# Linear attention: segment 1's query and key projections ahead of the first score, parts written one by one, ternary factors later

## The chip, the cores and the metric

The kernel runs on one core of a Trainium2 chip, as one launch. The metric is device time in microseconds (us). The core's engines run their own instruction streams and meet at semaphores: TensorE (PE in the profile; PEld are its weight loads), VectorE (DVE), ScalarE (ACT), GpSimd (POOL), and SyncE (SP), which here issues all DMAs.

## The reference

Four layers follow each other on an input of 4 x 1024 tokens of width 256: linear attention with decay, a gated MLP with ternary weights, softmax attention with rotary positions, and a second ternary MLP. Each is added to its input and layer-normalised. The change lies in the first. Cut to what matters:

```
def _L0_attn_ref(x, slope_rate, W_qkvu, W_out):          # BLOCK = 32, 16 heads of 16
    qkvu = x @ W_qkvu.T
    q, k, v, u = jnp.split(qkvu, 4, axis=-1)
    q = _silu(to_heads(q)); k = _silu(to_heads(k)); v = to_heads(v)
    def step(kv, inp):
        qi, ki, vi = inp
        qkv_none_diag = jnp.einsum('bhmd,bhde->bhme', qi * q_decay, kv)
        qk = jnp.einsum('bhmd,bhsd->bhms', qi, ki) * diag_decay
        qkv_diag = jnp.einsum('bhms,bhse->bhme', qk, vi)
        kv_new = block_decay * kv + jnp.einsum('bhsd,bhse->bhde', ki * k_decay, vi)
        return (kv_new, qkv_none_diag + qkv_diag)
    ...
    o = o * jax.lax.rsqrt(jnp.mean(o * o, axis=-1, keepdims=True) + EPS)
    return (u * o) @ W_out.T
```

The ternary weights of the following MLP are rounded to -1, 0 or 1 times the mean magnitude of their group of 64:

```
scale = jnp.clip(jnp.mean(jnp.abs(w_g), axis=-1, keepdims=True), 1e-08, None)
q = jnp.clip(jnp.round(w_g / scale), -1, 1)
```

## The kernel before

The 4096 tokens are eight segments of 512 (`SEGS`, `T`), each of four chunks of 128 (`GRP`); blocks of the recurrence are 128 tokens wide here instead of 32. Two segments make a sequence.

`linear_steps()` writes one list of steps by hand, and each engine's function (`linear_pe`, `linear_act`, `linear_dve`, `linear_pool`, `linear_sp`) walks through that same list and issues its own part of each step. So a step's place in the list is its place in all five streams. The kinds of step that matter:

- `("qk", s, blk)`: a query or key projection of segment s. There are four, in the order q half 0, k half 0, q half 1, k half 1. TensorE multiplies (L549), ScalarE applies SiLU (L652) and copies the hi part in bf16 (L655), GpSimd subtracts it (L789, `rest`). The rest of the same block is the step `("qk_rest", s, blk)`, which `work()` lays behind the next piece: ScalarE copies the mid part (L659), GpSimd subtracts again and writes the lo part (L794). So each value is held as three bf16 parts (`L.parts`, four buffers). SyncE writes the three parts to DRAM (L846, `parts_dram`), 128 KB each.
- `("fetch", s, half)`: SyncE waits for the writes of q and k of this half, and from segment 1 on for the last score of the previous segment in this half, and reads them back as two stacks, `q_stack` and `k_stack`, of 48 + 32 + 16 rows (L864, six DMAs, 1.5 MB). In them the products of parts of different order lie along the contraction.
- `("score", s, half, c, par)`: four matmuls of the stacks (L579) for four heads of a chunk, which VectorE multiplies by the decay (L732, `scored`). `("weigh", ...)`: TensorE multiplies `scored` by the values (L597), for every second one also `qT` by the carried state (L593). There are 16 score and weigh steps in a segment; scores run two ahead of the weighing, in three PSUM banks.
- `u`, `v`, `state`: gate and value projections, and the state carried on; on GpSimd the state's decay and sum (L810, L813).
- `gate`, `meansq`, `root`, `y`, `ln`: what makes the output of the segment before and its layer norm.
- `("quant", c, phase)`: the ternary weights of the next layer in 12 chunks, four entries for each, of which one is taken at every even score position from segment 1 on. `("quant_end",)` follows: GpSimd reduces the highest scale over all partitions (L481, `top_scale`), and VectorE works out four small factors from it (L486 to L494).

Segment s's attention carries the projections of segment s + 1 between its scores; before the step `main` only segment 0 is projected. `load_xT` (L823) brings the input of a segment two ahead, after the last value step of the segment that held its buffer; `load_x` (L826) brings the residual input. The MLP begins after the last `y`, at 335 us.

All DMAs of this stage go out through SyncE, one after the other, and SyncE's waits for semaphores stand in the same stream.

Of the kernel before, what the change touches and what calls it, by code (L numbers as in the profile page):

```python
# [5 lines left out]
F32 = mybir.dt.float32  # L6
# [128 lines left out]
def linear_steps():  # L135

    steps, rest = [], []

    def projections(s):
        for blk in (0, KB, 1, KB + 1):  # L140
            yield [("qk", s, blk)]
        yield [("u", s, 0)]
        yield [("u", s, 1), ("decay_q", s)]
        for i in range(GRP):
            yield [("v", s, i)]
        yield [("state", s, i) for i in range(GRP) if (s * GRP + i) % TB != TB - 1]

    def outputs(s):
        yield [("ln", s - 1)] * (s > 0) + [("root", s)]
        for i in range(GRP):  # L150
            yield [("y", s, i)]

    def work(piece):
        left = rest[:]
        rest.clear()
        steps.extend(piece)
        rest.extend(("qk_rest", *step[1:]) for step in piece if step[0] == "qk")
        steps.extend(left)

    for n, piece in enumerate(projections(0)):  # L160
        work(piece)
        if n in (2, 4):
            steps.append(("fetch", 0, n // 2 - 1))
    quant = [[("quant", c, phase) for phase in phases] for c in range(12) for phases in (("wb", "mag"), ("sum",), ("gate",), ("sign", "add"))]
    quant.append([("quant_end",)])
    steps.append(("main",))
    pending = []
    for s in range(SEGS):
        proj = list(projections(s + 1)) if s + 1 < SEGS else []
        outs = list(outputs(s - 1)) if s else []  # L170
        pieces = proj[:3] or [[], [], []]
        proj = proj[3:]
        for k in range(5):
            pieces += outs[k:k + 1] + proj[k:k + 1]
        pieces += proj[5:]
        pairs = [(half, c, par) for half in range(KB) for c in range(GRP) for par in range(2)]
        steps += [("score", s, *pairs[0]), ("score", s, *pairs[1])]
        for n, (half, c, par) in enumerate(pairs):
            if n + 2 < len(pairs):
                steps.append(("score", s, *pairs[n + 2]))  # L180
            work(pieces.pop(0) if pieces else [])
            steps.append(("weigh", s, half, c, par))
            if (c, par) == (0, 1):
                steps += pending
                pending = []
                if s and half == 0:
                    pending = [("meansq", s - 1)]
            elif n == 2:
                steps += pending
                pending = []  # L190
            if s and n % 2 == 0 and quant:
                steps += quant.pop(0)
            if (c, par) == (GRP - 1, 1):
                pending = [("gate", s, half)]
                if s + 1 < SEGS:
                    steps.append(("fetch", s + 1, half))
    steps += pending + [("meansq", SEGS - 1)]
    for piece in outputs(SEGS - 1):
        steps += piece
    for phases in quant:  # L200
        steps += phases
    return steps
# [15 lines left out]
def program(nc, x_d, xT_d, slope_rows_d, slope_heads_d, w_qkvu_d, w_out_d, w_gu_d, w_proj0_d,  # L218
            w_qkv_d, b_qk_d, b_v_d, w_o_d, b_o_d, w_fc_d, w_proj1_d, const_d, rows_d, out_d):
    with ExitStack() as whole:  # L220
# [14 lines left out]
        ident = const[:, C_ID:C_ID + P]  # L235
        group_ones = sb("group_ones", [P, P], BF16)
        ln_eps = sb("ln_eps", [P, 1], F32)
        act_spare = sb("act_spare", [P, 1], F32)
        power = sb("minus_half", [P, TB], F32)
        attn_eps = sb("attn_eps", [P, 1], F32)  # L240
        x = sb("x", [P, NT, D], F32)
# [379 lines left out]
        def linear_act(act):  # L621
            e = act.e
            act.wait_ge("eps_set", 3)
            e.activation(act_spare[:, :], ln_eps[:, :], ACT.Exp)
            act.wait_ge("const_in", 16)
            act.wait_ge("lin_slopes", 2)
            for half in range(KB):
# [9 lines left out]
            act.wait_ge("lin_karg", 1)  # L637
            e.activation(L.k_decay[:, :], L.k_arg[:, :], ACT.Exp).then_inc(signals["lin_tables"], 1)
            e.activation(group_ones[:, :], const[:, C_GRP:C_GRP + P], ACT.Copy).then_inc(signals["lin_ones"], 1)
            act.wait_ge("zero_v", 1)  # L640
            for kind, *a in lin.steps:
                if kind == "qk":
# [48 lines left out]
        def linear_dve(dve):  # L691
# [14 lines left out]
            for kind, *a in lin.steps:  # L706
# [33 lines left out]
                elif kind == "meansq":  # L740
                    s, = a
                    dve.wait_ge("m_sum", s + 1)
                    dve.wait_ge("rms_root", s)
                    e.transpose(L.msq[:, :], bank[lin_ring.bank("meansq", s)][:, 0:P]).then_inc(signals["o_meansq"], 1)
                elif kind == "ln":
                    s, = a
                    ln_apply(dve, s, s % 2, s * GRP, GRP)
                elif kind == "root":
                    s, = a
                    dve.wait_ge("rms_root", s + 1)  # L750
                    dve.wait_ge("y_added", GRP * (s - 1))
                    e.reciprocal(L.inv[:, s % 2, :], L.root[:, s % 2, :]).then_inc(signals["rms_inv"], 1)
                    dve.wait_ge("rms_inv", s + 1)
                    dve.wait_ge(f"x_in{s * GRP // TB}", 16)
                elif kind == "y":
                    s, i = a
                    n = lin.nth("y", s, i)
                    xt = x[:, s * GRP + i, :]
                    dve.wait_ge("y_sum", n + 1)
                    e.scalar_tensor_tensor(out=xt, in0=bank[lin_ring.bank("y", s, i)][:, 0:D], scalar=L.inv[:, s % 2, i:i + 1], in1=xt,  # L760
                                           op0=ALU.mult, op1=ALU.add).then_inc(signals["y_added"], 1)
                    dve.wait_ge("y_added", n + 1)
                    ln_stats(dve, 0, s % 2, i, s * GRP + i, ln_free(0, s))
                elif kind == "quant":
                    c, phase = a
                    if phase == "sum":
                        out = bank[lin_ring.bank("quant", c, phase)]
                        dve.wait_ge("tq_sum", c + 1)
                        quant_dve(dve, 0, L.tq, c, phase, out).then_inc(signals["tq_scale"], 1)
                    else:  # L770
                        quant_dve(dve, 0, L.tq, c, phase, None)
                elif kind == "quant_end":
                    quant_end_dve(dve, 0)

        def linear_pool(pool):
# [43 lines left out]
        def linear_sp(sp):  # L819
# [17 lines left out]
            quant_sp(sp, 0, L.tq, 0)  # L837
            e.dma_start(L.w_out[:, :, :], w_out_d.rearrange("(k p) n -> p k n", p=P)).then_inc(signals["w_out_in"], 16)
            for kind, *a in lin.steps:
                if kind == "qk_rest":  # L840
                    s, blk = a
                    n = lin.nth("qk_rest", s, blk)
                    sp.wait_ge("qk_lo", n + 1)
                    for c in range(PARTS):
                        at = c if blk < KB else PARTS - 1 - c
                        e.dma_start(part_d[0][s, blk, at].rearrange("d h t -> h d t"), L.parts[:, n % 4, c, :]).then_inc(signals[f"lin_part{n % 4}"], 16)  # L846
                elif kind == "v":
# [636 lines left out]
        def rotary_act(act):  # L1484
            e = act.e
            for kind, *a in rot_steps:
# [16 lines left out]
                                 ACT.Copy).then_inc(signals["rq_hi"], 1)  # L1503
                elif kind == "ln_before":
                    ln_root(act, 1, (SEGS - 1) % 2, (SEGS - 1) * GRP, GRP, ln_free(1, SEGS - 1))
                    e.activation(act_spare[:, :], ln_eps[:, :], ACT.Exp)
            act.wait_ge("rq_rot", NT)

        def rotary_dve(dve):
# [504 lines left out]
```

## Time and profile before

| | us |
|---|---|
| Runs (three) | 1286.26 median, 1286.01 to 1289.6 |
| The profiled execution | 1284.96 |
| Its span, first to last instruction | 1283.1 |
| TensorE busy | 1182.1 (92% of the span) |
| ScalarE busy | 908.5 (71%) |
| VectorE busy | 708.6 (55%) |
| GpSimd busy | 429.2 (33%) |
| Mean granted TensorE clock | 0.977 of full speed |

The linear attention takes the first 335 us; the softmax attention later in the kernel is held by ScalarE's exponentials. First scores of segments 0 to 7 start at 37.6, 75.6, 113.5, 149.6, 188.2, 224.4, 261.9 and 297.4 us. A row of a timeline gives the start and the duration, the engine and line, output and inputs, and in brackets how long the engine was idle before it and what released it. A matmul of f32 operands is recorded more than once per instruction, which is why a projection of two matmuls stands as x4.

### The profile page before, as it was taken

The page shows a single profiled execution, that of the slowest core. Times are in us where ns is not written, and L with a number is a line of the kernel's source. Part 1 is how long each engine was busy: PE and PEld are TensorE (multiplying, and loading weights), DVE is VectorE, ACT ScalarE, POOL GpSimd, SP SyncE. Part 2 cuts the span into 40 slices and gives each one's busy share as a digit, 9 for nine tenths or more (in the row PEclk, how much of TensorE's full clock was granted, in tenths as well). Part 3 has the DMA queues.
Part 4 walks back from the last instruction along what each step waited for, and adds up shares of the span by engine and source line. Part 5 has one row for each costly group of instructions (what it writes and reads, how often), then busy time and mean ns, then how long its engine had stood idle before and what let it go on. Part 6 is the DMA issues. An engine that isn't in the chain of part 4 may idle for free.

```text
span 1283.1 us, 21968 instructions
## 1 busy us (share of the span) xinstructions
PE 1182.1 (92%) x8248; PEld 556.7 (43%) x8248; DVE 708.6 (55%) x1421; ACT 908.5 (71%) x1317; POOL 429.2 (33%) x408
## 2 busy tenths in 40 slices
PE   6879899997899799899889999999999999989997
PEld 3445555555456466666511112222222222256665
DVE  3347788776689888788721212323222321376776
ACT  5334234441487777333389999999999999988884
POOL 4435555662153444355560000001000100055542
PEclk9889999997999999999989999999999999999999
DMA  5897876863100000033211111011011000000001
GB/s 154 198 185 157 171 187 149 193 143 72 50 1 2 1 1 2 4 98 116 67 37 37 49 38 34 26 33 34 26 33 34 26 26 26 1 1 18 34 34 50
DMA packets 51527, 81.61 MB, mean 64 GB/s; under 512 B 6988, under 2 KB 36428, under 8 KB 48332
## 3 DMA queue, kind: packets, MB, share of 16 engines
q1 hardware_dynamic: 51416, 80.15, 25.5%
q8 instruction: 67, 1.10, 0.4%
q14 instruction: 44, 0.36, 0.1%
HBM read 54.96 MB, written 25.17 MB: 62 GB/s over the span
## 4 chain that ended last, share of the span: by engine, by line
PE 40%; ACT 19%; issue 14%; DVE 2%; POOL 0%; ACTq 0%; DVEq 0%; POOLq 0%
ACT prob L1789 17%; PE psum L973 8%; PE psum L1464 4%; PE psum L1288 4%; PE psum L993 4%; PE psum L1257 4%; PE psum L1770 3%; PE psum L1759 2%; PE psum L1467 2%; PE psum L1731 2%; PE psum L1480 1%; PE psum L1267 1%; PE psum L615 1%; DVE x L396 1%; PE psum L1454 1%
## 5 line engine op out<-in xcount | busy, mean ns | idle before, releaser
L1789 ACT ACTIVATE prob<-psum 128x1024 f32<-128x1024 f32 x512 | 472.2, 1224 | 6.9 <-PE psum L1759 4.1
L1770 PE MATMUL psum<-prob,v_all 128*32 128x512 f32 x2048 | 274.8, 608 | 0.0
L1759 PE MATMUL psum<-q_stack,k_stack 51*128 51x512 f16 x1024 | 187.8, 389 | 25.0 <-issue 3.0
L1759 PEld LDWEIGHTS psum<-q_stack,k_stack 51*128 51x128 f16 x1024 | 45.1, 93 | 296.2 <-ACT prob L1789 279.3
L1805 DVE STREAM_TRANSPOSE turned<-psum 128x512 f32<-128x512 f32 x32 | 22.9, 717 | 237.7 <-PE psum L1770 237.7
L973 PE MATMUL psum<-xT,w_first 128*128 128x512 f16 x512 | 121.6, 383 | 9.1 <-ACT gate L1014 4.9
L1183 POOL TENSOR_TENSOR total<-total,square_h 128x512 f32<-128x512 f32 x56 | 82.3, 1469 | 121.8 <-ACT square_h L1034 112.6
L549 PE MATMUL psum<-xT,w_qkvu 128*128 128x512 f32 x192 | 96.9, 634 | 9.1 <-DMA w_qkvu<-in_w_qkvu 9.1
L474 POOL TENSOR_TENSOR tq_diff<-tq_mag,tq_raw 128x512 f32<-128x512 bf16 x8 | 9.3, 1165 | 279.2 <-DVE tq_mag L461 279.2
L732 DVE TENSOR_TENSOR scored<-psum,decay 128x512 f32<-128x512 f32 x128 | 85.3, 680 | 29.5 <-PE psum L579 29.3
L1388 POOL TENSOR_TENSOR hidden<-gate 128x512 f32<-128x512 f32 x64 | 74.3, 1160 | 77.2 <-ACT gate L1309 70.9
L973 PEld LDWEIGHTS psum<-xT,w_first 128*128 128x128 bf16 x512 | 49.9, 99 | 60.5 <-issue 5.5
L1770 PEld LDWEIGHTS psum<-prob,v_all 128*32 128x32 f32 x2048 | 40.8, 108 | 72.6 <-issue 71.4
L597 PE MATMUL psum<-scored,v_pad 128*32 128x128 f32 x1024 | 55.5, 291 | 15.8 <-DVE scored L732 15.8
L1738 DVE TENSOR_TENSOR x<-psum,x 128x256 f32<-128x256 f32 x32 | 13.5, 423 | 100.5 <-PE psum L1731 100.4
L1554 POOL TENSOR_TENSOR prob<-prob,const 128x512 f32<-128x512 f32 x32 | 52.5, 1640 | 48.3 <-DVE prob L1518 48.3
L1288 PE MATMUL psum<-w_second,hidden_parts 128*128 128x256 bf16 x512 | 65.2, 273 | 0.9 <-DVE hidden_parts L1355 0.8
L1257 PE MATMUL psum<-xT,w_first 128*128 128x512 f16 x256 | 65.7, 381 | 0.3 <-DVE xT L1347 0.3
L579 PE MATMUL psum<-q_stack,k_stack 96*128 96x128 bf16 x512 | 50.4, 229 | 15.8 <-DMA k_stack<-parts_dram 15.8
L993 PE MATMUL psum<-w_second,hidden_parts 128*128 128x256 bf16 x512 | 64.7, 272 | 0.0
L1464 PE MATMUL psum<-prob 128*128 128x512 f32 x128 | 61.3, 602 | 0.3 <-ACT prob L1492 0.3
L1014 ACT ACTIVATE gate<-psum 128x512 f32<-128x512 f32 x64 | 38.1, 595 | 30.6 <-PE psum L973 29.9
(181 smaller groups left out, 1999.5 us busy)
## 6 DMA issues: line engine op xcount, KB each, us to landing
parts_dram<-parts SPq DMA_DIRECT2D x96, 128.0 KB
parts_dram<-parts SPq DMA_DIRECT2D x32, 256.0 KB, 3.0
q_stack<-parts_dram SPq DMA_DIRECT2D x16, 384.0 KB, 6.0
k_stack<-parts_dram SPq DMA_DIRECT2D x16, 384.0 KB, 6.9
q_stack<-parts_dram SPq DMA_DIRECT2D x96, 64.0 KB, 2.1
k_stack<-parts_dram SPq DMA_DIRECT2D x96, 64.0 KB, 2.1
xT<-in_xT SPq DMA_DIRECT2D x8, 512.0 KB, 4.8
q_stack<-parts_dram SPq DMA_DIRECT2D x16, 256.0 KB, 7.7
```

What stands on the lines that cost most here:

```text
L549: m = e.matmul(out, L.w_qkvu[:, k, col:col + P], L.xT[:, s % 2, k, :], start=k == 0, stop=k == KB - 1, skip_group_check=True)
L732: e.tensor_tensor(L.scored[:, n % 3, :].rearrange("p (h t) -> p h t", h=HU), bank[n % 3].rearrange("p (h t) -> p h t", h=HU), L.decay[:, a ...
L973: m = e.matmul(out, M.w_in[:, k, col:col + P], M.xT[:, g % 2, part, k, :], start=first, stop=last, skip_group_check=True)
L993: m = e.matmul(bank[5 + at % 2][:, 0:D], M.parts[:, g % SLOTS, part, hb, n * P:(n + 1) * P], w_proj[:, hb, :], start=first, stop=last, ski ...
L1183: e.tensor_tensor(M.total[:, g % 2, :], M.total[:, g % 2, :], M.square[:, b % HRING, :], ALU.add).then_inc(signals["mh_total"], 1)
L1257: m = e.matmul(bank[b % 3], M.w_in[:, k, hb * P:(hb + 1) * P], M.xT[:, g % 2, part, k, :], start=k == 0 and part == 0, stop=k == KB - 1 an ...
L1288: m = e.matmul(bank[5 + at % 2][:, 0:D], M.parts[:, g % SLOTS, part, hb, n * P:(n + 1) * P], w_proj[:, hb, :], start=hb == 0 and part == 0 ...
L1388: e.tensor_tensor(M.hidden[:, b % HRING, :], gate, gate, ALU.mult).then_inc(signals["re_h"], 1)
L1464: m = e.matmul(bank[p], R.xT[:, s, k, :], R.w_qkv[:, k, 0:QK], start=k == 0, stop=k == KB - 1, skip_group_check=True)
L1759: m = e.matmul(pairs[r][:, h * N:(h + 1) * N], A.k_stack[head_rows(h), s, pair, kb * P:(kb + 1) * P], A.q_stack[head_rows(h), s, pair, th ...
L1770: m = e.matmul(out_bank(n)[j * HP:(j + 1) * HP, :], v_all[:, b * TB + kb, unit * HU + j, :], A.prob[:, n % 3 * 2 + j // 2, j % 2 * N:(j % ...
L1789: e.activation(A.prob[:, buf, :], pairs[k % 3][:, :], ACT.Exp, scale=SCORE_SCALE).then_inc(signals["a_exp"], 1)
```

## The change

Three things, and one that goes with them.

1. Segment 1's four query and key projections are issued before the step `main`, thus before the first score, instead of between the scores of segment 0. Segment 0's first fetch stands one projection later in the list (behind the fourth instead of the third).
2. SyncE writes each of a block's three parts at its own signal: the hi part in the step `qk` (signal `qk_hi`), mid and lo in `qk_rest` (`qk_mid`, `qk_lo`). Before, all three waited for the lo part. This holds for all segments.
3. `quant_end` is followed by four empty entries, and VectorE's factors by a step of their own, `quant_factors`. GpSimd's reduction stays in `quant_end`.
4. ScalarE runs a SiLU on a spare element before its first wait for a projection; the load of the table stands ahead of that.

```
-        if n in (2, 4):
-            steps.append(("fetch", 0, n // 2 - 1))
+        if n in (3, 4):
+            steps.append(("fetch", 0, n - 3))
+    ahead = list(projections(1))
+    for piece in ahead[:2 * KB]:
+        work(piece)
...
-    quant.append([("quant_end",)])
+    quant += [[("quant_end",)], [], [], [], [], [("quant_factors",)]]
...
-        proj = list(projections(s + 1)) if s + 1 < SEGS else []
+        proj = (list(projections(s + 1)) if s else ahead[2 * KB:]) if s + 1 < SEGS else []
...
+            e.activation(act_spare[:, 1:2], ln_eps[:, :], ACT.Silu)
             act.wait_ge("zero_v", 1)
...
-                elif kind == "quant_end":
+                elif kind == "quant_factors":
                     quant_end_dve(dve, 0)
...
-                if kind == "qk_rest":
+                if kind in ("qk", "qk_rest"):
                     s, blk = a
-                    n = lin.nth("qk_rest", s, blk)
-                    sp.wait_ge("qk_lo", n + 1)
-                    for c in range(PARTS):
+                    n = lin.nth("qk", s, blk)
+                    for c, ready in ((0, "qk_hi"),) if kind == "qk" else ((1, "qk_mid"), (2, "qk_lo")):
+                        sp.wait_ge(ready, n + 1)
                         at = c if blk < KB else PARTS - 1 - c
```

TensorE, around the first score (L579 before, L582 after; `lin_stack0` is the signal of segment 0's fetch of half 0). Before:

```order
L569 MATMUL psum<-v_pad,k_dec 128x128 [waits kv_masked]
L569 MATMUL psum<-v_pad,k_dec 128x128
L579 MATMUL psum<-q_stack,k_stack 128x128 [waits lin_stack0,lin_ones]
L579 MATMUL psum<-q_stack,k_stack 128x128 x11
L549 MATMUL psum<-xT,w_qkvu 128x512 [waits xt_in1,kv_masked]
L549 MATMUL psum<-xT,w_qkvu 128x512
L597 MATMUL psum<-scored,v_pad 32x128 [waits s_decayed,zero_v]
L597 MATMUL psum<-scored,v_pad 32x128 x3
```

Now:

```order
L572 MATMUL psum<-v_pad,k_dec 128x128 [waits kv_masked]
L572 MATMUL psum<-v_pad,k_dec 128x128
L552 MATMUL psum<-xT,w_qkvu 128x512 [waits xt_in1,kv_masked]
L552 MATMUL psum<-xT,w_qkvu 128x512
L552 MATMUL psum<-xT,w_qkvu 128x512 [waits kv_masked]
L552 MATMUL psum<-xT,w_qkvu 128x512
L552 MATMUL psum<-xT,w_qkvu 128x512 [waits kv_masked]
L552 MATMUL psum<-xT,w_qkvu 128x512
L552 MATMUL psum<-xT,w_qkvu 128x512 [waits qk_silu]
L552 MATMUL psum<-xT,w_qkvu 128x512
L582 MATMUL psum<-q_stack,k_stack 128x128 [waits lin_stack0,lin_ones]
L582 MATMUL psum<-q_stack,k_stack 128x128 x11
```

All four projections of segment 1 now stand between the states of segment 0 and its first score; the gate projections of segment 1 take their places behind it.

SyncE, from its first part write to the second fetch (`lin_part0` to `lin_part3` are the signals of the four part buffers). Before:

```order
L846 DMA parts_dram<-parts 8x16x512 [waits qk_lo]
L846 DMA parts_dram<-parts 8x16x512 x2
L846 DMA parts_dram<-parts 8x16x512 [waits qk_lo]
L846 DMA parts_dram<-parts 8x16x512 x2
L864 DMA q_stack<-parts_dram 48x4096 [waits lin_part1,lin_part0]
...
L846 DMA parts_dram<-parts 8x16x512 [waits qk_lo]
L846 DMA parts_dram<-parts 8x16x512 x2
L846 DMA parts_dram<-parts 8x16x512 [waits qk_lo]
L846 DMA parts_dram<-parts 8x16x512 x2
L864 DMA q_stack<-parts_dram 48x4096 [waits lin_part3,lin_part2]
```

Now:

```order
L850 DMA parts_dram<-parts 8x16x512 [waits qk_hi] x2
L850 DMA parts_dram<-parts 8x16x512 [waits qk_mid]
L850 DMA parts_dram<-parts 8x16x512 [waits qk_lo]
...
L850 DMA parts_dram<-parts 8x16x512 [waits qk_hi]
L850 DMA parts_dram<-parts 8x16x512 [waits qk_mid]
L850 DMA parts_dram<-parts 8x16x512 [waits qk_lo]
L868 DMA q_stack<-parts_dram 48x4096 [waits lin_part1,lin_part0]
...
L850 DMA parts_dram<-parts 8x16x512 [waits qk_mid]
L850 DMA parts_dram<-parts 8x16x512 [waits qk_lo]
L868 DMA q_stack<-parts_dram 48x4096 [waits lin_part3,lin_part2]
```

Ten writes stand before the first fetch and two behind it, where there were six and six. Further on, the load of xT for segment 3 stands before the first fetch of segment 1 instead of behind it.

VectorE, at the start of segment 7 and in its second half. Before:

```order
L732 TENSOR_TENSOR scored<-psum,decay 128x512 [waits o_sum,s_sum] x3
L486 RECIPROCAL one_by_z<-top_scale 128x1 [waits tq_all]
L488 TENSOR_SCALAR in_factor<-one_by_z 128x1 [waits tq_z]
L489 SCALAR_TENSOR_TENSOR h_factor<-one_by_z 128x1
L492 TENSOR_TENSOR rms_eps<-h_factor 128x1 [waits tq_h]
L494 TENSOR_SCALAR rms_eps<-rms_eps 128x1 [waits tq_eps]
L732 TENSOR_TENSOR scored<-psum,decay 128x512 [waits o_sum,s_sum]
L739 TENSOR_TENSOR uT<-uT,psum 128x512 [waits o_square]
```

Now:

```order
L736 TENSOR_TENSOR scored<-psum,decay 128x512 [waits o_sum,s_sum] x4
L743 TENSOR_TENSOR uT<-uT,psum 128x512 [waits o_square]
...
L743 TENSOR_TENSOR uT<-uT,psum 128x512 [waits u_set,o_square]
L736 TENSOR_TENSOR scored<-psum,decay 128x512 [waits o_sum,s_sum]
L489 RECIPROCAL one_by_z<-top_scale 128x1 [waits tq_all]
L491 TENSOR_SCALAR in_factor<-one_by_z 128x1 [waits tq_z]
L492 SCALAR_TENSOR_TENSOR h_factor<-one_by_z 128x1
L495 TENSOR_TENSOR rms_eps<-h_factor 128x1 [waits tq_h]
L497 TENSOR_SCALAR rms_eps<-rms_eps 128x1 [waits tq_eps]
L736 TENSOR_TENSOR scored<-psum,decay 128x512 [waits o_sum,s_sum] x3
```

The five small instructions have moved from score position 0 to position 10 of segment 7.

## Rows read from the trace of the kernel before

**Rows 1.** The page: busy times by engine, and the group of score matmuls.
```profile
PE 1182.1 (92%) x8248; PEld 556.7 (43%) x8248; DVE 708.6 (55%) x1421; ACT 908.5 (71%) x1317; POOL 429.2 (33%) x408
...
L579 PE MATMUL psum<-q_stack,k_stack 96*128 96x128 bf16 x512 | 50.4, 229 | 15.8 <-DMA k_stack<-parts_dram 15.8
```
**Rows 2.** Timeline of TensorE, segments 0 to 2: start, duration, instructions, idle before.
```profile
37.61 1.44 PE L579 MATMUL psum<-q_stack,k_stack 96*128 96x128 bf16 x12 [8.23 <-DMA k_stack<-parts_dram]
38.85 2.99 PE L549 MATMUL psum<-xT,w_qkvu 128*128 128x512 f32 x4
42.35 1.94 PE L549 MATMUL psum<-xT,w_qkvu 128*128 128x512 f32 x4
...
67.42 0.64 PE L597 MATMUL psum<-scored,v_pad 128*32 128x128 f32 x16
75.62 1.46 PE L579 MATMUL psum<-q_stack,k_stack 96*128 96x128 bf16 x12 [7.56 <-DMA k_stack<-parts_dram]
76.88 3.73 PE L549 MATMUL psum<-xT,w_qkvu 128*128 128x512 f32 x4
...
113.48 0.84 PE L579 MATMUL psum<-q_stack,k_stack 96*128 96x128 bf16 x12
```
**Rows 3.** Timeline of SyncE's issues, 25 to 101 us: start, time on SyncE.
```profile
25.98 0.35 SPq L864 DMA_DIRECT2D q_stack<-parts_dram  x1
...
40.97 0.31 SPq L864 DMA_DIRECT2D q_stack<-parts_dram  x1
...
43.19 0.42 SPq L864 DMA_DIRECT2D k_stack<-parts_dram  x1
...
44.12 0.58 SPq L823 DMA_DIRECT2D xT<-in_xT  x1
48.02 11.62 SPq L846 DMA_DIRECT2D parts_dram<-parts  x12
61.48 0.33 SPq L864 DMA_DIRECT2D q_stack<-parts_dram  x1
...
64.18 0.42 SPq L823 DMA_DIRECT2D xT<-in_xT  x1
...
100.84 0.59 SPq L864 DMA_DIRECT2D k_stack<-parts_dram  x1
```
**Rows 4.** Issues with us to landing, for those at 43.19, 44.12 and 100.84.
```profile
k_stack<-parts_dram SPq DMA_DIRECT2D x1, 128.0 KB, 9.4
...
xT<-in_xT SPq DMA_DIRECT2D x1, 512.0 KB, 13.3
...
k_stack<-parts_dram SPq DMA_DIRECT2D x1, 128.0 KB, 10.4
```
**Rows 5.** Timeline of ScalarE and GpSimd before the first fetch.
```profile
12.98 1.28 ACT L652 ACT_TABLE_LOAD   x1 [2.71 <-PE psum L549]
...
22.76 2.27 POOL L794 TENSOR_TENSOR parts<-rest,parts 128x512 bf16<-128x512 f32 x2
```
**Rows 6.** Timeline of segment 7's start, all engines.
```profile
302.02 0.65 PE L597 MATMUL psum<-scored,v_pad 128*32 128x128 f32 x8 [3.54 <-DVE scored L732]
...
309.49 0.38 POOL L481 PARTITION_ALL_REDUCE top_scale<-peak  x1 [5.53 <-issue]
309.90 0.17 DVE L486 RECIPROCAL one_by_z<-top_scale 128x1 f32<-128x1 f32 x1 [6.75 <-POOL top_scale L481]
...
311.38 0.65 PE L597 MATMUL psum<-scored,v_pad 128*32 128x128 f32 x8 [4.53 <-DVE scored L732]
```
**Rows 7.** Windows: us, busy PE, PEld, DVE, ACT, POOL, then PEclk, DMA share, GB/s.
```profile
313.00:314.00 1.00, 1.00 (x4) 0.82 (x3) 0.96 (x4) 0.07 (x1) 0.00 (x0) 0.50 0.00 0
...
317.00:318.00 1.00, 1.00 (x11) 0.24 (x11) 0.58 (x2) 0.00 (x0) 0.00 (x0) 0.78 0.00 0
```
**Rows 8.** Chain that ended last, two output projections of segment 6.
```profile
312.57 1.81 PE psum L615 x4
...
318.35 0.92 PE psum L615 x4
```

More of the change, by code:

```diff
@@ L237, in program @@
         ln_eps = sb("ln_eps", [P, 1], F32)
-        act_spare = sb("act_spare", [P, 1], F32)
+        act_spare = sb("act_spare", [P, 3], F32)
         power = sb("minus_half", [P, TB], F32)
@@ L623, in linear_act @@
             act.wait_ge("eps_set", 3)
-            e.activation(act_spare[:, :], ln_eps[:, :], ACT.Exp)
+            e.activation(act_spare[:, 2:3], ln_eps[:, :], ACT.Exp)
             act.wait_ge("const_in", 16)
@@ L1505, in rotary_act @@
                     ln_root(act, 1, (SEGS - 1) % 2, (SEGS - 1) * GRP, GRP, ln_free(1, SEGS - 1))
-                    e.activation(act_spare[:, :], ln_eps[:, :], ACT.Exp)
+                    e.activation(act_spare[:, 0:1], ln_eps[:, :], ACT.Exp)
             act.wait_ge("rq_rot", NT)
```

## The prediction

> **What bounds the kernel now.** I read the page first. TensorE is busy for 92% of the span, and of its idle time at the score matmuls (L579) 15.8 us is put down to `k_stack`, the stack that a DMA brings [rows 1]. Only two waits make that up, and TensorE's timeline shows both in the linear attention stage, ahead of the first score of segment 0 (8.23 us, until 37.61) and of segment 1 (7.56 us, until 75.62) [rows 2]. The change works on exactly these, and on a third wait 230 us later. The question for each is what ends last there.
>
> For the first two I went from TensorE to SyncE's timeline and then to the issues with their times to landing. One chain runs through them. The fetch of segment 0, half 0 (six DMAs) is issued from 25.98 and has landed when the score starts, at 37.6. Then the six part writes queued behind it land, and SyncE, which waits for them, issues the fetch of half 1 at 40.97; it has landed at 43.19 + 9.4 = 52.6. Load `x` and load `xT` follow (xT: 44.12 + 13.3 = 57.4), then the twelve writes of segment 1 and the fetch of its half 0, issued from 61.48 and landed when the score starts, at 75.6 [rows 2 to 4]. From 40.97 to 75.6 something of that queue is always moving: the writes had been issued by 59.64 but stood behind xT. So the second wait is a full queue, not a late projection. That is what I build the first term on.
>
> The third wait: VectorE sits 6.7 us before `one_by_z` because GpSimd's `partition_all_reduce` only ends at 309.87, and TensorE idles 4.53 us until the next `scored` is there (311.38) [rows 6]. Here an instruction, not work, holds VectorE.
>
> **Part 1: segment 1's projections ahead of the first score.** Four projections of two matmuls each (four records each in the trace) leave segment 0's attention and go into the first idle stretch. One costs 1.94 us, the first of them 2.99 at the lower clock [rows 2]. Four are 7.8 us in a hole of 8.2. TensorE's work before it ended at 29.4, 0.4 of it now earlier for ScalarE's sake, so the first score starts at about 29.0 + 7.8 = 36.8 against 37.61, and the attention of segment 0 (37.61 to 68.06) shrinks from 30.45 us by 2.99 + 3 x 1.94 = 8.8 and by the 0.6 us that twelve scores cost at the lower clock (1.44 against 0.84), to 21.0. It ends at 57.8 instead of 68.06. On TensorE that is 10 us. But none of it is worth anything by itself, for segment 1's first score waits for the queue. TensorE will wait there from 57.8 on, some 16 us instead of 7.56.
>
> What moves the queue, step by step:
> - The ACT table load of 1.28 us at 12.98 goes under the wait for the first matmul (2.71 us) [rows 5]. ScalarE's first part is ready 1.3 us earlier; GpSimd, which takes 1.16 us for each of eight subtractions and is then nearly full, ends the third block's last part about 0.7 us earlier: 22.76 + 1.16 - 0.7 = 23.2.
> - The parts written as ready: fetch 0 stood behind six writes, now behind ten, the last of them the third block's lo part. One write takes SyncE 0.6 us. Fetch 0 goes out at 24.1 instead of 25.98. It takes 11.6 us (25.98 to 37.6); with a write still in the rings I give it 0.5 us more: landed at 36.2.
> - Behind it two writes are left instead of six. The six took 37.6 to 40.97, so two take 1.2: fetch 1 goes out at 37.4 instead of 40.97, **3.6 us earlier**.
> - From there the queue carries the same bytes, and takes 40.97 to 75.6 = 34.6 us; but the load of xT for segment 3, which stood behind the fetch of segment 1 (64.18 after 61.48), now stands before it, as segment 1's value steps come in segment 0's first half. It is 512 KB; x and xT, 1.5 MB together, took 52.6 to 57.4, so a third of 4.8 us is 1.6, and I take 1.9, since the fetch is then itself behind it. 37.4 + 34.6 + 1.9 = 73.9.
>
> So the first score of segment 1 comes at 73.9 instead of 75.6: **-1.7 us**. Bounds: if the earlier parts bring nothing, fetch 1 is still 2.2 earlier by the four writes fewer, and with xT at twice its share (3.2) the score comes 1.0 later; if xT is absorbed and the half microsecond isn't lost, 4.1 earlier. I stay near the middle because each link is a row. Beside it the fetch of half 1 of segment 0 (landed 37.4 + 11.6 = 49.0) is needed by the ninth score group at about 50; were it late, it would only eat the wait of 16 us. ScalarE's hi part of segment 1's last block must wait until segment 0's last block has left its buffer, which stands behind fetch 0 (37.4); behind that instruction are the other parts and the eviction of u, which TensorE needs only from 39. Nothing.
>
> The low clock after the second wait (TensorE's first projection of segment 1 at 3.73 us against 1.94 [rows 2]) is there before and after. I take it as unchanged; a longer wait could shift it by 1 us either way.
>
> The Trainium skill, "DMA: Bandwidth & Descriptors", section on the anatomy of one DMA, gives a DMA about 2 us and its bytes at 436 GB/s. By it a fetch of 1.5 MB would be through in some 5.6 us, no queue would stand before segment 1, and the projections would be gained whole. The trace has 11.6 us for such a fetch with nothing before it (40.97 to 52.6) [rows 3, 4], so I go by the trace and keep the rule's case as a rival.
>
> **Part 2: the same split in segments 2 to 7.** Each hi part goes out before its block's lo part is ready. Bytes and count are unchanged: 96 writes. TensorE doesn't wait for the stack there (all of the 15.8 us lies in the two waits), so a fetch issued about 1 us earlier gives nothing: 0. It costs something only if the fetch comes later than its slack: segment 2's landed at 100.84 + 10.4 = 111.2 for a score at 113.48, 2.2 us [rows 2 to 4]. 0 to +2 per segment; I take 0.
>
> **Part 3: factors later.** GpSimd's reduction stays where it is; the five small VectorE instructions on its result come five even steps, ten score groups, later. GpSimd has nothing queued behind the reduction. By then it has been done for some 5 us, so VectorE waits for nothing; what they make is first needed in the MLP after 335. Gone are the 4.53 us of TensorE's wait. And more: TensorE has been at 0.50 since the 3.54 us wait before 302.02, and got back to full speed only in 317 to 318, six us after it went on at 311.38 [rows 6, 7]. Between 311.38 and 317.66 it did at half clock what at full takes 3.5 us (an output projection of four records: 1.81 against 0.92 [rows 8]). Without the second wait it is at work from 302.02 on and should be up at about 308. So up to 2.8 us more. VectorE is nearly full here too (0.96 busy in 313 to 314 [rows 7]), but without its wait it will have `scored`, `uT` and `scored` behind it already, three instructions of about 0.7. Bounds: -4.5 and -7.3, from which the five factors (0.73 us, at a place where VectorE is 0.6 to 0.9 us ahead of TensorE) may take up to 0.7. I take **-5.8**.
>
> **Sum.** -1.7 + 0 - 5.8 = -7.5. The profiled execution took 1284.96 us (span 1283.1 and 1.9 around it): 1277.5. The median of the runs is 1286.26, 1.3 higher, so for a median I say **1278.8 us**, 0.58% less. What a measurement can tell from no change is 0.3%, 3.9 us: 1282.4.
>
> **The rivals.**
> - *The queue takes the first term.* xT ahead of the fetch and ten writes before fetch 0 cost as much as the earlier issue brings. For it: the queue is full from 41 to 76. Against: two writes instead of six behind fetch 0 is a plain 2.2 us. -5.8: 1280.5. 15%.
> - *The queue gives more.* xT slips in without delaying the fetch: -3.6 - 5.8 = -9.4: 1276.9. 7%. And, if fetches were so short that TensorE went on without a wait at 57.8: -17.8 - 5.8 = -23.6: 1262.7. 2%, since two fetches in the trace took 11.6 us each. This last is the rival that the Trainium skill's figures for a DMA speak for.
> - *Half of part 3 only, and a late segment 1.* Clock stays low as long as before, the factors cost 0.7 (-3.8), and segment 1 comes 1 us later: -2.8: 1283.5. No change that can be measured. 10%.
> - *Slower.* The hi writes of segments 2 to 7 now go into the rings while the fetch of half 1 is landing, and one-part writes with a wait each delay the next fetch of half 0. It decides from the point where that fetch comes more than about 2 us later. Were it 4 us late in each of six segments, TensorE would wait 2 us at each first score, 12 in all, less 7.5: +4.5, 1290.8. For it: the slack is thin. Against: SyncE has only one write left, not three, when the last part is ready. 6%.
> - *The change doesn't do what it says:* the order shows that it does, and the factors can't meet an unfinished reduction.
>
> **How the numbers follow.** My forecast has 60%; with the cases above 100. 8 in 10 of it lies from 1275.5 to 1283.5: low end a full clock gain and a queue 1 us better, high end the case of no change. Faster: 60 + 15 + 9 less some tails, 80%. Within 0.3%: the fourth case and the tail of the first rival, 14%. Slower 6%.
>
> **What would show it.** TensorE's wait before segment 1's first score at about 16 us, ending at 73 to 75, and put down to `k_stack`; the first wait gone or under 1 us, no clock below 1.00 between 30 and 60; SyncE's fetches at about 24, 37 and 58; `one_by_z` with no wait for `top_scale`, TensorE's wait of 4.53 us gone, and full clock back before 310. Segment pitches of 36 to 38 us unchanged. I am wrong if segment 1 starts before 71 or after 76, if a DMA wait stands at segments 2 to 7, or if the stage after 300 shortens by less than 4 us.

## The result and the profile after

| | before | after |
|---|---|---|
| median of five timed executions, us | 1286.22 (1283.17 to 1289.6) | 1279.19 (1278.72 to 1281.1) |
| ratio, 95% interval | | 0.9948 (0.9935 to 0.996) |
| profiled execution, us (span) | 1284.96 (1283.1) | 1281.1 (1279.3) |
| first score of segment 1 | 75.62 | 76.24 |
| first score of segment 7 | 297.36 | 298.10 |
| first TensorE work of the MLP | 335.41 | 330.01 |
| from there to the end of the span | 947.7 | 949.3 |

The kernel is 7.0 us faster by its medians; 1278.8 was forecast. A second measurement of it gave a ratio of 0.9951 (0.9938 to 0.9964). In the pair of profiles the linear attention stage is 5.4 us shorter and what follows it 1.6 us longer. Over the thirteen profiles of this case, of eleven kernels, that last stretch took 946.9 to 949.9 us without an order, so the 1.6 us are not the change's.

The page of the kernel after: the engines' busy times, and the group of the score matmuls (L582, formerly L579), whose last column is the idle time before them.

```profile
PE 1175.0 (92%) x8228; PEld 554.6 (43%) x8248; DVE 709.2 (55%) x1421; ACT 908.9 (71%) x1318; POOL 429.4 (34%) x408
...
L582 PE MATMUL psum<-q_stack,k_stack 96*128 96x128 bf16 x512 | 49.4, 226 | 24.3 <-DMA k_stack<-parts_dram 18.1
```

TensorE waits longer for the stack than before, 18.1 against 15.8 us [rows 1], and the kernel is still faster. Its timeline (start, duration, line, operation, count, and in brackets the idle time before it and what ended it) shows where the 18.1 us lie:

```profile
29.30 7.03 PE L552 MATMUL psum<-xT,w_qkvu 128*128 128x512 f32 x16
...
37.41 0.83 PE L582 MATMUL psum<-q_stack,k_stack 96*128 96x128 bf16 x12 [1.07 <-DMA k_stack<-parts_dram]
38.08 1.94 PE L552 MATMUL psum<-xT,w_qkvu 128*128 128x512 f32 x4
...
58.57 0.65 PE L600 MATMUL psum<-scored,v_pad 128*32 128x128 f32 x16
...
76.24 1.46 PE L582 MATMUL psum<-q_stack,k_stack 96*128 96x128 bf16 x12 [17.02 <-DMA k_stack<-parts_dram]
77.49 3.73 PE L552 MATMUL psum<-xT,w_qkvu 128*128 128x512 f32 x4
...
114.17 0.84 PE L582 MATMUL psum<-q_stack,k_stack 96*128 96x128 bf16 x12
```

The four projections fill the hole at 29.30 in 7.03 us, the clock stays up (first scores 0.83 against 1.44, first projection 1.94 against 2.99 [rows 2]), and segment 0 is through at 59.2. Then TensorE stands for 17.02 us, and segment 1 starts no earlier: 76.24 against 75.62. In this pair of profiles all that TensorE gained in segment 0 went into this one wait. Its pitch to segment 2 is 37.93, as before (37.86).

SyncE's issues, same columns (a group's duration spans its waits):

```profile
14.46 10.14 SPq L850 DMA_DIRECT2D parts_dram<-parts  x10
24.72 0.38 SPq L868 DMA_DIRECT2D q_stack<-parts_dram  x1
...
27.46 1.21 SPq L850 DMA_DIRECT2D parts_dram<-parts  x2
38.46 0.31 SPq L868 DMA_DIRECT2D q_stack<-parts_dram  x1
...
41.98 0.42 SPq L830 DMA_DIRECT2D x<-in_x  x1
42.45 0.59 SPq L827 DMA_DIRECT2D xT<-in_xT  x1
43.08 14.43 SPq L850 DMA_DIRECT2D parts_dram<-parts  x12
57.55 0.48 SPq L827 DMA_DIRECT2D xT<-in_xT  x1
59.97 0.33 SPq L868 DMA_DIRECT2D q_stack<-parts_dram  x1
```

And the landing of segment 3's xT, from the view of the DMAs issued in 57.5 to 58 (size, median time to landing):

```profile
xT<-in_xT SPq DMA_DIRECT2D x1, 512.0 KB, 9.4
```

The queue's second fetch goes out at 38.46 instead of 40.97 [rows 3], with two writes behind fetch 0, as forecast. But xT, at 57.55, now stands ahead of segment 1's fetch, and lands at 57.55 + 9.4 = 66.95. The twelve writes ahead of it had landed by 63.5 (SyncE's fetch of half 1, which waits for the last of them, goes out at 63.60): some 3.4 us for the 512 KB, where 1.9 was forecast. From 62 to 76 all engines stand and the DMA engines are full (columns: the stretch and its length; busy us and instructions of TensorE, its weight loads, VectorE, ScalarE and GpSimd; granted clock, DMA share, GB/s):

```profile
62.00:76.00 14.00, 0.00 (x0) 0.00 (x0) 0.00 (x0) 0.00 (x0) 0.00 (x0) 0.51 1.02 178
```

The third wait, in segment 7, first from the timeline (TensorE's, GpSimd's and VectorE's rows), then two stretches of 1 us with the columns just named:

```profile
302.76 0.66 PE L600 MATMUL psum<-scored,v_pad 128*32 128x128 f32 x8 [3.54 <-DVE scored L736]
...
308.31 1.08 PE L618 MATMUL psum<-w_out,uT 128*128 128x256 f32 x4
...
310.42 0.38 POOL L484 PARTITION_ALL_REDUCE top_scale<-peak  x1 [5.71 <-issue]
...
318.99 0.15 DVE L489 RECIPROCAL one_by_z<-top_scale 128x1 f32<-128x1 f32 x1
```

```profile
307.00:308.00 1.00, 1.00 (x16) 0.53 (x12) 0.68 (x2) 0.30 (x1) 0.00 (x0) 0.52 0.00 0
308.00:309.00 1.00, 1.00 (x11) 0.87 (x8) 0.96 (x4) 0.00 (x0) 0.00 (x0) 1.00 0.02 8
```

The reduction ends at 310.80, still after 5.71 us of GpSimd's idle time, but VectorE comes to its result only at 318.99 and waits for nothing (6.75 us before [rows 6]). TensorE's wait of 4.53 us is gone, that of 3.54 before it is not. A small new one stands right behind the five factors, which VectorE ends at 319.78; neither profile of the old kernel (before, before again) has one there:

```profile
320.45 0.42 PE L600 MATMUL psum<-scored,v_pad 128*32 128x128 f32 x8 [0.57 <-DVE scored L736]
```

The clock is at 1.00 from 308 on, 5.2 us after TensorE went on at 302.76, where before it was still 0.78 in 317 to 318, 5.6 us and more after 311.38 [rows 6, 7]. From segment 7's first score to the MLP, before and after (columns as above):

```profile
297.36:335.41 38.05, 26.29 (x277) 17.72 (x273) 24.77 (x64) 4.16 (x8) 6.31 (x9) 0.78 0.12 23
```

```profile
298.10:330.01 31.91, 24.04 (x276) 16.01 (x273) 24.74 (x64) 4.16 (x8) 6.32 (x9) 0.89 0.15 28
```

TensorE does the same work in 2.2 us less (26.29 to 24.04), at a mean clock of 0.89 instead of 0.78, and idles 3.9 us less (11.76 to 7.87), which is the 4.53 us less the new 0.57. In the chain that ended last the MLP's first TensorE work (start, duration) stands here:

```profile
330.01 0.64 PE psum L962 x4
```

So this stretch is 6.1 us shorter.

### The profile page after: what moved, and what is told of

It reads as the page before. It is cut to its first block, busy times and chain, and to the rows that moved or that the text cites. A ratio compares the mean times of both kernels' runs of the same rounds, so it can differ in the third digit from the quotient of the medians.

```text
span 1279.3 us, 21949 instructions
## 1 busy us (share of the span) xinstructions
PE 1175.0 (92%) x8228; PEld 554.6 (43%) x8248; DVE 709.2 (55%) x1421; ACT 908.9 (71%) x1318; POOL 429.4 (34%) x408
## 4 chain that ended last, share of the span: by engine, by line
PE 49%; ACT 20%; issue 16%; DVE 7%; DMA 3%; POOL 3%; SPq 2%; ACTq 0%; DVEq 0%; POOLq 0%
ACT prob L1793 17%; PE psum L977 8%; PE psum L1292 4%; PE psum L552 4%; PE psum L1468 4%; PE psum L1261 4%; PE psum L997 4%; PE psum L1774 3%; PE psum L1763 2%; PE psum L1471 2%; PE psum L1735 2%; PE psum L600 2%; PE psum L582 2%; DVE scored L736 2%; DMA parts_dram<-parts 1%
## 5 line engine op out<-in xcount | busy, mean ns | idle before, releaser
L977 PE MATMUL psum<-xT,w_first 128*128 128x512 f16 x512 | 124.2, 389 | 8.1 <-ACT gate L1018 5.2
L582 PE MATMUL psum<-q_stack,k_stack 96*128 96x128 bf16 x512 | 49.4, 226 | 24.3 <-DMA k_stack<-parts_dram 18.1
L1261 PE MATMUL psum<-xT,w_first 128*128 128x512 f16 x256 | 66.1, 383 | 0.3 <-DVE xT L1351 0.3
```

Source lines behind the costliest of these rows:

```text
L977: m = e.matmul(out, M.w_in[:, k, col:col + P], M.xT[:, g % 2, part, k, :], start=first, stop=last, skip_group_check=True)
L1261: m = e.matmul(bank[b % 3], M.w_in[:, k, hb * P:(hb + 1) * P], M.xT[:, g % 2, part, k, :], start=k == 0 and part == 0, stop=k == KB - 1 an ...
```

## The experiments

Each result is the ratio to the old kernel, taken again beside it, with its 95% interval, then the new median in us. Old and new start below means: fetches and projections as before, or as after. "Issue" is SyncE's fetch of segment 0, half 1; "score" the first score of segment 1. The stretch between the two is the queue.

**The new kernel once more, and the old one.** No edit; two more profiles.

> The changed kernel once more, for the spread of segment 1's first score between executions (76.2 in its profile, 72.9 in that of the same stage with the factors at position 0) and for its ratio in a second set of runs. Chain of fetches: 72.9 to 76.3, mean 74.5; ratio 0.994 to 0.996.

> The kernel before once more, one profile: first score of segment 1 at 75.6 to 76.6.

After again:

```profile
37.82 0.31 SPq L868 DMA_DIRECT2D q_stack<-parts_dram  x1
```

```profile
76.13 1.46 PE L582 MATMUL psum<-q_stack,k_stack 96*128 96x128 bf16 x12 [16.88 <-DMA k_stack<-parts_dram]
```

Before again, one execution (1287.17 us), 41.58 for the issue and:

```profile
76.51 1.46 PE L579 MATMUL psum<-q_stack,k_stack 96*128 96x128 bf16 x12 [6.64 <-DMA k_stack<-parts_dram]
```

One pair of profiles cannot tell the first term's size: the same code moves by nearly a microsecond here. The queue takes 38.3 and 37.8 us in the new kernel, 34.7 and 34.9 in the old.

**e1: the factors alone.** Before, with this:

```
-    quant.append([("quant_end",)])
+    quant += [[("quant_end",)], [], [], [], [], [("quant_factors",)]]
...
-                elif kind == "quant_end":
+                elif kind == "quant_factors":
```

> The kernel before with the factors' step alone (position 10 of segment 7 instead of 0). Theory A (the whole gain of the change is the wait for GpSimd's reduction and the low clock after it): first score of segment 1 stays at 75.6 us, the MLP's first TensorE work comes at 329.3 instead of 335.4, ratio to before 0.9945 to 0.9955 (6 to 7 us). Theory B (the projections ahead of the first score bring 1 to 2 us of the medians' 7): ratio 0.996 (5 us).

0.9952 (0.9936 to 0.9967), 1280.52 against 1285.88. TensorE in segment 7:

```profile
303.20 0.65 PE L597 MATMUL psum<-scored,v_pad 128*32 128x128 f32 x8 [3.53 <-DVE scored L732]
...
308.76 1.08 PE L615 MATMUL psum<-w_out,uT 128*128 128x256 f32 x4
```

Segment 7 to the MLP takes 31.90, as in the new kernel. This one edit has an effect of the size of the whole change, 6.2 us (4 to 8), as its first theory said.

**e2: everything but the factors.** After, with that edit undone:

```
-    quant += [[("quant_end",)], [], [], [], [], [("quant_factors",)]]
+    quant.append([("quant_end",)])
```

> The changed kernel with the factors back at position 0: segment 1's projections ahead, parts written one by one, table ahead. Theory A: first score of segment 1 at 76.2, MLP at 336.0, ratio 1.0005 (0.6 us slower). Theory B: first score at 74, ratio 0.9987.

0.9995 (0.9985 to 1.0005), 1284.95. Its first score:

```profile
72.87 1.46 PE L582 MATMUL psum<-q_stack,k_stack 96*128 96x128 bf16 x12 [16.03 <-DMA k_stack<-parts_dram]
```

The profile has the first score 2.8 us early, because in that execution the fetch went out at 36.08, and its MLP starts at 333.05. The timed runs say no change: at most 1.9 us faster, at most 0.6 slower; the profiled execution (1281.73 us) was the fastest of the twelve, 3.2 us below their median, so its early score speaks for that execution more than for the kernel. The three profiles with the new start have the score at 76.24, 76.13 and 72.87; those with the old one at 75.62, 76.51 and 76.56 (e1). The issue is 4.0 us earlier on the mean (41.5 to 37.5), the queue takes 2.9 longer (34.7 to 37.6), and 1.15 us are left. All of this comes from e2's one profile: the two of the whole change have a mean of 76.19, the three with the old start 76.23. Neither of the two theories is settled by e2 alone.

**e3: segment 3's xT behind the fetch again.** After, with:

```
-                    if i == GRP - 1 and s + 2 < SEGS:
+                    if i == GRP - 1 and s + 2 < SEGS and s != 1:
...
+                    if not half and s == 1:
+                        sp.wait_ge("v_sum", GRP * 2)
+                        load_xT(3)
```

> The changed kernel with the load of xT for segment 3 (512 KB) behind segment 1's first fetch again, as before. Theory A (rings are served in order and full, so each transfer ahead of that fetch costs TensorE its own time): first score of segment 1 at 76.2 - 3.4 = 72.8, 3.4 us less than the changed kernel, ratio to before 0.992. Theory C (the fetch is late for another reason, the writes or its own six DMAs; the xT load only fills gaps): 75.5 to 76.2, ratio 0.9948 as the changed kernel.

0.9932 (0.9917 to 0.9946), 1276.15. Issue 37.43, and:

```profile
71.57 1.46 PE L582 MATMUL psum<-q_stack,k_stack 96*128 96x128 bf16 x12 [13.54 <-DMA k_stack<-parts_dram]
```

The queue is back at 34.1 us, and the early issue comes through, as the first theory had it (72.8) and not the second (75.5 or later). So the displaced xT is what ate the first term, some 3 us (37.6 to 34.1). This rests on more than one profile: where xT stands ahead of the fetch (after, after again, e2, e6) the queue takes 36.8 to 38.3 us, where it stands behind (before, before again, e1, e3, e5) 34.1 to 35.1. The MLP starts at 325.13, 4.9 us earlier than after; by the ratios e3 gains 2 us, within the noise of both.

**e4 and e8: x out of the queue's way too.** Segment 0's x (1 MB) also stood in it. e4 is e3 with x behind both fetches of segment 1; e8 puts x between the two, and xT behind the second. e8 against e3:

```
                     if not half and s == 1:
+                        load_x(0)
+                    if half and s == 1:
                         sp.wait_ge("v_sum", GRP * 2)
                         load_xT(3)
-                    if half and s == 0:
-                        load_x(0)
```

> As the run before, and the load of x (1 MB) for the first sequence behind both fetches of segment 1. Theory A: another 2.9 us, first score of segment 1 at 69.9, TensorE's wait there 10.7 us instead of 17.0, ratio to before 0.990; if x then comes late for segment 0's outputs, a wait of VectorE appears at about 88 and takes some of it back. Theory C: no further gain, 75.5 to 76.2.

> The changed kernel with x (1 MB) between the two fetches of segment 1 and xT for segment 3 (512 KB) behind both, so that x is there before segment 0's outputs need it. Theory A: first score of segment 1 at 70.5 as with both loads moved, segment 1's pitch back from 39.1 to 37.9 us, ratio to before 0.990. Rival: the pitch was long for another reason (the low clock), ratio 0.9915 as in the run with x last.

e4: 0.9914 (0.9897 to 0.9931), 1276.09; score 70.44. e8: 0.9902 (0.9885 to 0.992), 1273.71:

```profile
69.55 1.46 PE L582 MATMUL psum<-q_stack,k_stack 96*128 96x128 bf16 x12 [9.95 <-DMA k_stack<-parts_dram]
```

The queue takes 31.8 and 31.0 us. In e4 x lands only at 86.6, VectorE waits 1.83 us for it, and segment 1's pitch is 39.1 where it is 36.4 to 37.9 with x in its old place; a gain in front was partly given back behind. e8, with a pitch of 38.0, is the fastest of all kernels here: 5.5 us below the new kernel's first median, 6 us by the ratios (0.9902 against 0.9948), whose intervals don't meet.

**e5 and e6: which half of part 1.** e5 is before with only the writes split; e6 is after with these lines and the later factors undone, so only the projections ahead, with the table load that goes with them.

```
-                if kind == "qk_rest":
+                if kind in ("qk", "qk_rest"):
...
-                    for c in range(PARTS):
+                    for c, ready in ((0, "qk_hi"),) if kind == "qk" else ((1, "qk_mid"), (2, "qk_lo")):
+                        sp.wait_ge(ready, n + 1)
```

> The kernel before with the split of the part writes alone (each at its own signal). Theory A (the stage is a chain of fetches through full rings): fetch 0 goes out at about 24.4 instead of 26.0 to 26.3, five writes behind it instead of six, fetch 1 2.2 us earlier (39.0 to 39.5), the rings then take 34.6 us as before, first score of segment 1 at 73.8 against 75.6 and 76.6 in the two profiles with the old start; ratio to before 0.998. Theory D (the projections' place is what brings fetch 1 forward): no shift, 75.6 to 76.6, ratio 1.000.

> Segment 1's projections ahead and the table load ahead, but each block's three writes together at its lo part, and factors at position 0. Theory A: nine writes before fetch 0 and three behind it, fetch 0 at 25.2, fetch 1 at about 39, then 34.6 + 2.7 us for the displaced xT load: first score of segment 1 at 76.3, ratio 1.000. Theory D: 74.5 as with split writes, ratio 0.9995.

e5: 0.9984 (0.9973 to 0.9995), 1283.88; issue 39.13, score 74.18. e6: 1.0016 (1.0004 to 1.0029), 1287.86; issue 40.23 and:

```profile
77.27 1.46 PE L582 MATMUL psum<-q_stack,k_stack 96*128 96x128 bf16 x12 [15.86 <-DMA k_stack<-parts_dram]
```

The two halves have opposite signs. The split writes let the queue start 2.4 us earlier than the old kernels' mean and leave its order alone (35.05). The projections ahead bring xT in front (37.0) and start it only 1.3 earlier. Both effects are some 2 us, near the limit of what the runs can tell, and together they are nothing (0.9984 x 1.0016 = 1.0000), which is what e2 measured for both at once (0.9995). The table load was not tried alone.

**e9: are the writes what fills the queue?** While part writes move, half of the DMA engines' time is used; before, in 56 to 62 (xT lands at 57.4, the fetch goes out at 61.48):

```profile
56.00:62.00 6.00, 6.00 (x59) 4.33 (x57) 3.35 (x6) 1.25 (x4) 1.31 (x2) 1.00 0.55 193
```

e9 is e8 with the scratch laid out so that a write's outer dimension is 16 rather than 8; the price is a fetch of twelve DMAs to 16 partitions each instead of six to 16 to 48.

```
-        part_d = [nc.dram_tensor("parts_dram0", [SEGS, 2 * KB, PARTS, HD, HB, T], BF16, kind="Internal").ap(),
+        part_d = [nc.dram_tensor("parts_dram0", [SEGS, 2 * KB, PARTS, HB, HD, T], BF16, kind="Internal").ap(),
...
+                        for c in range(n):
+                            to = slice(row, row + HD)
...
+                                e.dma_start(stack[to, half], part.rearrange("h d t -> d h t")).then_inc(signals[f"lin_stack{half}"], 16)
```

> As the run before, but the parts lie in DRAM as heads x width x time, so that a write is a plain tile of 128 rows, and a fetch is twelve DMAs of 16 rows and 128 KB instead of six. Theory A' (a write holds half the DMA engines for 0.69 us and would take half that on all): the twelve writes of segment 1 take 4.5 us instead of 8.5, first score of segment 1 at 66.5. Rival E (a DMA costs the rings about 1.2 us whether it has 48 or 16 rows, as the last DMAs of each fetch show): a fetch takes 14 us instead of 10, first score of segment 1 at 75 or later, and TensorE waits for stacks in segments 2 to 7 too, ratio above 1.00.

0.9972 (0.9957 to 0.9986); 0.0070 or 9 us above e8. The writes did get faster (378 GB/s in 58 to 60 us, between the landing of xT and the fetch, with the DMA engines full), but the fetch got slower: out at 59.99, landed at 76.05, 16 us where e8's took 13.9 (55.68 to 69.55). So the first score came at 76.1, where the rival said 75 or later and the theory 66.5; the rival's ratio above 1.00 did not come. And the first fetch landed 15.5 us after its issue at 24.46, where the new kernel's took 12.6. The waits of TensorE in 34 to 330 (total, times, longest):

```profile
PE psum L582 <- DMA k_stack<-parts_dram: 18.8, 6, 10.8
```

The fetches' form costs more than the writes' spread gives. A layout with both wasn't tried.

**e10: are the projections ahead worth anything once the queue is free?** e8 with these undone:

```
-        if n in (3, 4):
-            steps.append(("fetch", 0, n - 3))
-    ahead = list(projections(1))
-    for piece in ahead[:2 * KB]:
-        work(piece)
+        if n in (2, 4):
+            steps.append(("fetch", 0, n // 2 - 1))
```

> The best version so far (split writes, table ahead, x and xT for segment 3 behind segment 1's first fetch, factors later) with segment 1's projections back between segment 0's scores. Theory A (projecting ahead shortens nothing on the chain of fetches): fetch 1 at 38.5, xT landed at 52, writes as they are ready until about 56, fetch of segment 1 issued at 56 into empty rings, 11.6 us: first score of segment 1 at 67.6, TensorE busy until about 66.5, ratio to before 0.989. Rival D' (with the two loads gone the writes are late, and the projections ahead pay): first score at 71 to 72, ratio 0.9915.

0.9912 (0.9898 to 0.9925), 1275.31.

```profile
71.97 1.46 PE L579 MATMUL psum<-q_stack,k_stack 96*128 96x128 bf16 x12 [3.24 <-DMA k_stack<-parts_dram]
```

The score comes 2.4 us later than in e8, at the 71 to 72 that the rival D' named, not at 67.6. With the loads out of the way the parts are late: GpSimd ends segment 1's last one in e10 at 54.93 (first row), in e8 at 43.19 (second row), and the fetch goes out at 57.89 against 55.68.

```profile
52.63 2.30 POOL L795 TENSOR_TENSOR parts<-rest,parts 128x512 bf16<-128x512 f32 x2
```

```profile
40.92 2.27 POOL L798 TENSOR_TENSOR parts<-rest,parts 128x512 bf16<-128x512 f32 x2
```

Yet the MLP starts at 324.45 in e10 and at 324.35 in e8, and the ratios' intervals overlap. Most of the 2.4 us were lost in e8's profile in segment 5, behind a wait of 2.11 us for `scored` which both have; there the clock fell in e8 and not in e10 (1.00 in the same stretch), and the pitch to segment 6 is 39.2 us against 37.6:

```profile
224.41:227.41 3.00, 3.00 (x5) 0.93 (x4) 1.29 (x3) 0.00 (x0) 2.25 (x3) 0.57 0.94 179
```

So the projections ahead do bring the first score forward once the queue is free, but whether they earn their place in the kernel's time is not settled; it is at most a few us. TensorE's wait of 9.95 us is not the sign of it: it was longer in the kernel that started earlier.

## Why the prediction was right

*Part 3, -5.8.* Right, by the mechanism named. -6.1 in the profile (38.05 to 31.91), 31.98 us for the stretch in the second, 31.90 in e1; e1's ratio is worth 6.2 us. The clock was up at 308, as said ("up at about 308"). The terms: 4.53 us of the wait gone, 2.2 of the 2.8 allowed for the clock, and 0.57 given back behind the five factors, for which up to 0.7 was allowed. (By the rows named for the clock, 1.81 against 0.92, the 6.28 us would be 3.2 at full clock and not 3.5; the allowance should have been 3.1.)

*Part 2, 0.* Right. No wait for the stack in segments 2 to 7. From segment 1's first score to segment 7's it is 221.74 before and 221.86 after. In the nine profiles with x in its old place (before and after twice each, e1, e2, e3, e5, e6) it lies at 221.2 to 222.0, and the split writes make no difference: 221.2, 221.3, 221.7 and 222.0 without them.

*Part 1, -1.7.* Not shown, and probably too large. In the pair of profiles it was +0.6; by the means of the profiles of the whole change and of the old start it is 0.0 (76.19 against 76.23), and -1.15 only with e2's profile, the fastest of its twelve executions; e2's ratio says -0.6 us (-1.9 to +0.6), e5 and e6 together 0.0. Both profiles of the new kernel, 76.24 and 76.13, lie outside of the 73 to 75 that I said would show the term, and outside the bound of 76 from which I called myself wrong. The links:
- Fetch 0 out at 24.72 (24.1 said), landed 12.6 us later (12.1 said): the first score stands at 37.41 instead of 36.8, with a wait of 1.07. Both were forecast half a microsecond too early.
- Fetch 1: 3.6 us earlier was said; 2.5 in the pair. With e3, e4 and e8, whose code is the new kernel's up to this issue, six profiles have a mean of 37.8, 3.7 earlier than the old starts' 41.5. This link held.
- The queue: 34.6 + 1.9 was said; 37.6 on the mean. The term that was mis-sized is xT's: 2.9 us on the mean, 3.4 by its landing, where I took 1.9 from a third of the time of x and xT. e3 shows that it is xT's: with xT moved back the queue's time is the old one.
- TensorE idle for 17.0 us (16 said), clock 0.51 in 62 to 76, then 1.46 and 3.73 for the first score and projection as before: the longer wait cost no more in clock.

*The sum.* -7.5 was forecast; -7.0 came in the first measurement, 0.9951 or -6.3 in the second. By parts it is -6.1 and, for the rest, some -0.5 by the ratios (0.9948 for the change against 0.9952 for e1; e2's 0.9995), of which neither nothing nor the -1.7 is excluded. That fits the first rival, in which the queue takes the first term (-5.8), at least as well as the forecast, and for the reason that it gave. That the total came within 0.5 us of the forecast is in part luck: part 3 gave 0.3 more than said, part 1 less. The medians alone can't tell between 1278.8 and 1280.5: 1279.19 and 1280.8 were measured. The rival in which the queue gives 3.6 us is beyond e2's interval; that of half of part 3, that of a long loss in segments 2 to 7 and that of the short fetches (23.6 us) are out.

What I didn't see is that part 1 is two things of opposite sign (e5, e6), and that the order of two loads was worth more than the whole of it: e8 gets another 5 us by moving two loads.

## What to carry to other kernels

When an engine waits for a queue that is full from end to end, work moved ahead on the engine only makes the wait longer; ask what starts the queue and what stands in it ahead of the piece that is waited for, and move the loads that nobody needs yet. When steps move on a shared queue, list everything they issue: a load that goes ahead with its step can cost the waiter nearly its full time in the queue (2.9 of 3.4 us here). And an instruction that waits on a slow reduction may be moved later at little cost (0.57 us here) wherever its result is needed late; that was nearly the whole gain here, with the clock's recovery on top.

## What the hardware showed that I had not expected

The start of this program varies from execution to execution: six profiles of the same code up to there (after, after again, e2, e3, e4, e8) have the first fetch out at 22.80 to 25.34 and the second at 36.08 to 38.63. One pair of profiles could not carry a term of 2 us in this stage, and neither could the mean of three once one of them came from the fastest of twelve executions.

The same wait need not cost the same clock: behind an idle time of TensorE of 2.11 us in segment 5, the granted clock fell to 0.57 in one profile (e8) and stayed at 1.00 in another (e10), worth 1.6 us.

A 512 KB load placed ahead in the queue cost 2.9 to 3.4 us, about twice its third of the 4.8 us in which x and xT landed together. Twelve DMAs of 128 KB to 16 partitions each took 15.5 and 16 us (e9), 1.3 us for one; the same 1.5 MB in six DMAs to 16, 32 and 48 partitions took 11.6 in an empty queue before (1.9 for one) and 12.6 to 13.9 behind other work. So half the bytes a DMA bought only a third off its time. By the fit in the Trainium skill, "DMA: Bandwidth & Descriptors", section on the anatomy of one DMA, 1.5 MB taken as one DMA would need an estimated 5.6 us; the page gives that fit for DMAs issued by GpSimd, and these are six, issued by SyncE. No fetch of segments 0 and 1 named here came near it, and in e9 the number of DMAs and their form counted for more than the bytes.
